# A 10000 x 10000 matrix product on one core: buffers as six raw, three rounded and three rest slots, two PSUM sets in turn, the loops written out

**Profile.** How to read it: one execution, slowest core, us unless ns; L and a number is a source line. 1 busy time by engine, 2 the same in 40 slices (tenths; PEclk the granted TensorE clock), 3 DMA queues, 4 the chain that set the end, 5 groups by cost and what they waited for, 6 DMA issues and landing times.

```text
span 1175.1 us, 14913 instructions
## 1 busy us (share of the span) xinstructions
PE 1125.3 (96%) x4998; PEld 920.2 (78%) x4998; DVE 959.1 (82%) x689; ACT 811.5 (69%) x551; POOL 35.1 (3%) x26
## 2 busy tenths in 40 slices
PE   6999999999999999999999999999999799999995
PEld 5888888878877778788778878888777688887784
DVE  5898888978877789887778889888687888877796
ACT  5676666766786677766857786677666766766684
POOL 0000000010000000200000011000000300000000
PEclk9999999999999999999999999999999999999998
DMA  9999999889999999999999999999999999999993
GB/s 358 403 380 394 355 373 345 325 318 361 377 347 349 362 382 362 359 349 353 345 370 380 389 361 338 357 360 359 372 362 346 354 353 354 350 352 373 365 368 114
DMA packets 68481, 416.40 MB, mean 354 GB/s; under 512 B 6752, under 2 KB 17008, under 8 KB 68048
## 3 DMA queue, kind: packets, MB, share of 16 engines
q1 hardware_dynamic: 68080, 415.44, 93.2%
q0 software_dynamic: 64, 0.07, 0.1%
q10 hardware_dynamic: 288, 0.13, 0.0%
HBM read 410.49 MB, written 5.12 MB: 354 GB/s over the span
## 4 chain that ended last, share of the span: by engine, by line
DMA 34%; PE 31%; DVE 15%; ACT 12%; issue 5%; SPq 3%; ACTq 0%; POOL 0%; DVEq 0%; POOLq 0%
DMA raw<-adj_T 33%; PE acc L563 30%; DVE lo L387 13%; ACT hi L268 10%; SPq L207 2%; PE aux L558 1%; ACT stage L316 1%; DVE hi L396 1%; DMA b_user_col<-b_user 1%; SPq L171 1%; DVE stats L431 0%; DVE hi L395 0%; SPq L204 0%; ACT stage L302 0%; DVE res L469 0%
## 5 line engine op out<-in xcount | busy, mean ns | idle before, releaser
L387 DVE TENSOR_TENSOR lo<-raw,hi 128x2000 fp32r<-128x2000 f32 x390 | 876.3, 2257 | 194.5 <-ACT hi L268 191.8
L268 ACT ACTIVATE hi<-raw 128x2000 fp32r<-128x2000 f32 (+1 forms) x395 | 738.7, 1878 | 329.8 <-DMA raw<-adj_T 280.6
L563 PE MATMUL acc<-hi,h_hi 128*128 128x512 f32 (+1 forms) x1580 | 432.0, 392 | 19.7 <-issue 9.1
L563 PE MATMUL acc<-lo,h_hi 128*128 128x512 f32 (+1 forms) x1580 | 431.0, 391 | 5.8 <-DVE lo L387 5.6
L563 PE MATMUL acc<-hi,h_lo 128*128 128x512 f32 (+1 forms) x1580 | 428.2, 389 | 0.0
L563 PEld LDWEIGHTS acc<-hi,h_hi 128*128 128x128 f32 x1580 | 294.5, 189 | 86.7 <-ACT hi L268 15.8
L563 PEld LDWEIGHTS acc<-lo,h_hi 128*128 128x128 f32 x1580 | 295.1, 188 | 77.1 <-DVE lo L387 17.9
L563 PEld LDWEIGHTS acc<-hi,h_lo 128*128 128x128 f32 x1580 | 297.4, 188 | 61.5
L257 POOL TENSOR_TENSOR res<-stage,res 128x512 f32<-128x512 f32 (+1 forms) x18 | 33.2, 1880 | 1125.8 <-ACT stage L302 1125.8
L558 PE MATMUL aux<-w_item,stage 128*128 128x128 f32 x158 | 23.5, 298 | 8.8 <-DMA w_user<-w_user_T 5.8
L558 PEld LDWEIGHTS aux<-w_item,stage 128*128 128x128 f32 x158 | 22.8, 212 | 10.2 <-DMA w_user<-w_user_T 5.8
(11 more groups left out here) (29 smaller groups left out, 52.2 us busy)
## 6 DMA issues: line engine op xcount, KB each, us to landing
raw<-adj_T SPq DMA_DIRECT2D x385, 1000.0 KB, 6.9
raw<-x_T SPq DMA_DIRECT2D x5, 1000.0 KB, 4.8
raw<-adj_T SPq DMA_DIRECT2D x5, 875.0 KB, 5.9
out<-stage SPq DMA_DIRECT2D x4, 960.0 KB, 8.2
stage<-item_T SPq DMA_DIRECT2D x3, 1024.0 KB, 8.7
raw<-adj_T SPq DMA_DIRECT2D x5, 250.0 KB, 4.5
stage<-item_T SPq DMA_DIRECT2D x1, 960.0 KB, 8.8
stage<-item_T SPq DMA_DIRECT2D x1, 768.0 KB, 9.1
```

The costliest lines, as they stand in the source:

```text
L268: act.activation(hi[0:rows, j, :], raw[0:rows, j, :], ACT.Copy).then_inc(hi_ready, 1)
L387: dve.tensor_tensor(lo[0:rows, j, :], raw[0:rows, j, :], hi[0:rows, j, :].bitcast(F32), ALU.subtract).then_inc(lo_ready, 1)
L563: return pe.matmul(acc[:, n, 0:WIDTH[n]], weights, moving[0:rows, j, n * BANK:n * BANK + WIDTH[n]], start=start, stop=stop)
```

**Starting point.**

| what | value |
|---|---|
| measured, median of 3 runs | 1184.95 us |
| the three runs | 1176.01, 1188.43, 1184.95 us |
| span of the profiled execution | 1175.1 us |
| PE busy, mean granted clock | 1125.3 us (96%), 0.993 |
| PEld / DVE / ACT / POOL busy | 920.2 / 959.1 / 811.5 / 35.1 us |
| data moved, mean rate | 416.40 MB, 354 GB/s |
| a 1 MB load of `raw`, issue to landing | 6.9 us (median of 385) |
| rounding one tile (ACT), its rest (DVE) | 1.88 us, 2.26 us |
| sixteen transposes of a group on PE | 1.91 us |
| tail step on PE | 1.17 us |

**Task.**

```python
# x, item_feat: (10000, 128) float32; adj: (10000, 10000) float32; W_*: (128, 128); b_*: (128,)
h = item_feat @ W_item.T + b_item
b = x @ W_user.T + b_user
y = x + relu(adj @ h + b)
out = (y - mean(y)) / sqrt(var(y) + 1e-5)      # over the 128 channels of each row
```

**Patch.** The twelve slots of 128 x 2000 become six of `raw`, three of `hi` and three of `lo`. A load waits for the `lo` of six steps earlier, a rounding for PE's step three earlier, a rest for PE's step three earlier. Step numbers run through all groups and slots are dealt by that number. The single accumulator and `aux` become two sets, `acc[0]` and `acc[1]`, used by the groups in turn: a group's transposes go back into its own set while the next group accumulates in the other. The first step of a group is then an ordinary step, and the last one waits for a whole `lo`. The relu, transposes, statistics, roots and normalising of a group go to given steps of the next, one bank or two tiles of 128 users in a step. All loops are written out.

```diff
-        raw = sb("raw", [P, SLOTS, GROUP_USERS])          # SLOTS = 4
-        hi = sb("hi", [P, SLOTS, GROUP_USERS], F32R)
-        lo = sb("lo", [P, SLOTS, GROUP_USERS], F32R)
+        raw = sb("raw", [P, RAWS, GROUP_USERS])           # RAWS, HIS, LOS = 6, 3, 3
+        hi = sb("hi", [P, HIS, GROUP_USERS], F32R)
+        lo = sb("lo", [P, LOS, GROUP_USERS], F32R)
...
-        acc = ctx.enter_context(nc.psum_tensor("acc", [P, BANKS, BANK], F32))
-        aux = ctx.enter_context(nc.psum_tensor("aux", [P, BANKS, BANK], F32))
+        acc = [ctx.enter_context(nc.psum_tensor(f"acc{i}", [P, BANKS, BANK], F32)) for i in range(2)]
...
+        def await_step(engine, s):
+            if s % STEPS == LAST_STEP:
+                engine.wait_ge(acc_done, (s // STEPS + 1) * BANKS)
+            else:
+                engine.wait_ge(step_done, s + 1 - s // STEPS)
...
+            def load(g, k):                                # SP
+                s, rows = g * STEPS + k, rows_of(k)
+                if s >= RAWS:
+                    sp.wait_ge(lo_ready, s - RAWS + 1)
...
+                sp.dma_start(raw[0:rows, s % RAWS, :], source).then_inc(raw_loaded[s % RAWS], 16)
...
-            with sp.Fori(1, GROUPS) as g:
-                load_start(g)
...
+            for g in range(1, GROUPS):
+                for k in range(STEPS):
+                    load(g, k)
+                    if k == STORE_AT:                      # 36
+                        sp.wait_ge(normed, g)
+                        store(g - 1, 0, SUBS)
...
+            def round_step(g, k):                          # ACT
+                s, rows = g * STEPS + k, rows_of(k)
+                if s >= HIS:
+                    await_step(act, s - HIS)
+                act.wait_ge(raw_loaded[s % RAWS], 16 * (s // RAWS + 1))
...
+                act.activation(hi[0:rows, s % HIS, :], raw[0:rows, s % RAWS, :], ACT.Copy).then_inc(hi_ready, 1)
...
-            with act.Fori(1, GROUPS) as g:
-                e = g - 1
-                for j in range(LAST_SLOT):
-                    act.wait_ge(step_done, g * COUNTED + (j - SLOTS + 2))
-                    round_tile(g, GROUP_START, j)
-                    if j == 0:
-                        relus(e)
...
+            for g in range(1, GROUPS):
+                e = g - 1
+                for k in range(STEPS):
+                    if RELU_AT <= k < RELU_AT + BANKS:     # 3
+                        take_relu(e, k - RELU_AT)
+                    if k == ROOT_AT:                       # 16
+                        take_root(slice(0, SUBS), g)
+                    if NORM_AT <= k < NORM_AT + SUBS // NORMS_A_STEP:   # 20, 2
...
+                        for s in range(first, first + NORMS_A_STEP):
+                            done = normalise(e, s)
...
+                    round_step(g, k)
...
+            for g in range(1, GROUPS):                     # DVE
+                for k in range(STEPS):
+                    if STATS_AT <= k < STATS_AT + BANKS:   # 10
+                        take_stats(g - 1, k - STATS_AT)
+                    if k == MERGE_AT:                      # 14
+                        dve.wait_ge(stats_taken, g * BANKS)
+                        merge_stats(0, HALF_SUBS)
...
+                    subtract_step(g, k)
...
-            def multiply_first_step(g):                    # PE
-                pe.wait_ge(lo_ready, g * COUNTED + 1)
-                for n in range(BANKS):
-                    if g is not FIRST_GROUP:
-                        pe.wait_ge(relu_done, g * BANKS + (n - BANKS + 1))
-                    multiply(n, 0, h_hi[:, 0, :], hi, start=True)
...
+                pe.wait_ge(hi_ready, s + 1)                # in multiply_step, the first step too
+                for n in range(BANKS):
+                    multiply(g, n, w_hi, m_hi, start=first)
+                for n in range(BANKS):
+                    multiply(g, n, w_lo, m_hi)
+                pe.wait_ge(lo_ready, s + 1)
+                for n in range(BANKS):
+                    done = multiply(g, n, w_hi, m_lo)
+                done.then_inc(step_done, 1)
...
-            with pe.Fori(1, GROUPS) as g:
-                multiply_first_step(g)
-                for k in range(1, LAST_STEP):
-                    if k == SLOTS:
-                        transpose_banks(g - 1)
-                    multiply_step(g, k)
-                multiply_last_step(g)
+            for g in range(1, GROUPS):
+                if g >= 2:
+                    pe.wait_ge(normed, g - 1)
+                for k in range(STEPS):
+                    if TRANSPOSE_AT <= k < TRANSPOSE_AT + BANKS:        # 6
+                        pe.wait_ge(y_ready, (g - 1) * BANKS + k - TRANSPOSE_AT + 1)
+                        transpose_bank(g - 1, k - TRANSPOSE_AT)
+                    multiply_step(g, k)
```

More of the change, by code:

```diff
@@ L40 @@
 WIDTH = [min(BANK, GROUP_USERS - n * BANK) for n in range(BANKS)]
+COLS = [slice(n * BANK, n * BANK + WIDTH[n]) for n in range(BANKS)]
 TAIL = 32
@@ L72 @@
 HALF_SUBS = SUBS // 2
[L75 to L80, removed]
+LAST_GROUP = GROUPS - 1
+RELU_AT = 3
+TRANSPOSE_AT = 6
+STATS_AT = 10
+MERGE_AT = 14
+ROOT_AT = 16
+SCALE_AT = 17
+NORM_AT, NORMS_A_STEP = 20, 2
+STORE_AT = 36
 def build(nc, adj_T, x_T, item_T, w_item_T, w_user_T, b_item, b_user, out):
@@ L124, in build @@
         item_loaded = [sem(f"item_loaded{i}") for i in range(2)]
-        raw_loaded = [sem(f"raw_loaded{j}") for j in range(SLOTS)]
+        raw_loaded = [sem(f"raw_loaded{j}") for j in range(RAWS)]
         ident_ready = sem("ident_ready")
@@ L167, in load_items @@
                              item_T[:, first * P:end * P]).then_inc(item_loaded[c % 2], 16)
[L169 to L198, removed]
+            def load(g, k):
+                s, rows = g * STEPS + k, rows_of(k)
+                if s >= RAWS:
+                    sp.wait_ge(lo_ready, s - RAWS + 1)
+                if k == X_STEP:
+                    source = x_T[g * P:(g + 1) * P, 0:GROUP_USERS]
+                else:
+                    first = ITEMS - TAIL if k == TAIL_STEP else (k if k < TAIL_STEP else k - 2) * P
+                    source = adj_T[g * ITEMS + first:g * ITEMS + first + rows, 0:GROUP_USERS]
+                sp.dma_start(raw[0:rows, s % RAWS, :], source).then_inc(raw_loaded[s % RAWS], 16)
@@ L200, in store @@
             def store(e, first, end):
                 whole = min(end, SUBS - 1)
-                rows = out[bass.ds(e * GROUP_USERS + first * P, (whole - first) * P), :]
+                rows = out[e * GROUP_USERS + first * P:e * GROUP_USERS + whole * P, :]
                 sp.dma_start(rows.rearrange("(s p) c -> p s c", p=P), norm[:, first:whole, :]
@@ L206, in store @@
                 if whole < end:
-                    sp.dma_start(out[bass.ds(e * GROUP_USERS + whole * P, SUB_USERS[whole]), :],
+                    sp.dma_start(out[e * GROUP_USERS + whole * P:(e + 1) * GROUP_USERS, :],
                                  norm[0:SUB_USERS[whole], whole, :]).then_inc(out_stored, 16)
             sp.dma_start(stage[:, 0, 0:BATCH * P], item_T[:, 0:BATCH * P]).then_inc(item_first_loaded, 16)
-            load(FIRST_GROUP, 0, 0)
+            load(0, 0)
             load_items(0, skip=BATCH)
-            for j in range(1, SLOTS):
-                load(FIRST_GROUP, 0, j)
+            for k in range(1, 4):
+                load(0, k)
@@ L236, in _ @@
-            e = GROUPS - 1
+            for k in range(4, STEPS):
+                load(0, k)
+                for c in range(2, CHUNKS):
+                    if k == c * CHUNK - 18:
+                        sp.wait_ge(h_psum_done, 4 * (c - 1))
+                        load_items(c)
+            for g in range(1, GROUPS):
[4 more added lines that the diff above has]
+                        store(g - 1, 0, SUBS)
@@ L252, in _, with add_residual @@
                                base=0, pattern=[[-1, P]], channel_multiplier=1).then_inc(ident_ready, 1)
[L254 to L261, removed]
+            def add_residual(e, n):
+                pool.wait_ge(relu_done, e * BANKS + n + 1)
+                pool.tensor_tensor(res[:, COLS[n]], relu[:, COLS[n]], res[:, COLS[n]], ALU.add).then_inc(y_ready, 1)
@@ L264, in _ @@
+            for e in range(LAST_GROUP):
+                for n in range(BANKS):
+                    add_residual(e, n)
+            add_residual(LAST_GROUP, 0)
+            add_residual(LAST_GROUP, BANKS - 1)
         @block.scalar
         def _(act):
[L266 to L285, removed]
-                for j in range(LAST_SLOT):
[L287 to L292, removed]
@@ L294, in round_h @@
-            def round_h(q, tiles=BATCH):
+            def round_step(g, k):
[3 more added lines that the diff above has]
+                act.wait_ge(raw_loaded[s % RAWS], 16 * (s // RAWS + 1))
+                if k == X_STEP:
+                    if g > 0:
+                        act.wait_ge(transposed, g * BANKS)
```

(230 more changed lines are left out.)

183 lines of the change are left out of this document (37 added, 146 removed).

**Effect.** The kernel now needs 3.8% less time.

The changed kernel takes 1139.13 us (median of 4 runs, 1138.63 to 1139.48) against 1181.18 us (4 runs, 1176.01 to 1188.43): a ratio of 0.9618, with a 95% interval of 0.957 to 0.9666, or 42 us less. The spread between runs went from 12 us to under 1 us.

The account below looks back on a forecast made before the run. The prediction took PE and the transfers to bind the kernel almost equally. It summed 12 us at the turn of the groups and 22 us in their body to 34 us off 1184.95, about 1151 us, between 1136 and 1174.

Parts of the forecast that it names:

- PE's least time for a group: Whole group on PE: 79 full steps of 2.71 us, tail step and transposes, 217.2 us at least.
- the turn of the groups: Between groups: removing PE's wait, four relus in a row and the loop's jump saves 3 us a group, 12 in all.
- the body: Steps within groups 1 to 4: six raw slots take load latency off the path, saving 22 us.
- the mechanism of the raw slots: Load, rounding and rest take 11.0 us against PE's 10.8 with four raw slots; six give 16.3 us.
- two thirds of the remaining 33 us: Share of the loss left after the turn that the change would recover within groups: 22 us.
- the 45 us that it counted as lost in groups 1 to 4: Groups take 228.4 us against PE's least 217.2, so 11.2 us a group are lost.
- can nearly keep up: Transfers in groups: PE would need 378 GB/s; they move 362, but reached 389 over 90 us in the first group.
- The rival that the prediction named: Full transfers and three rounded slots delay PE 3 us more a group, 1197 us; slower by over 1%: chance 0.05.
- PE's lead of two steps: Three rounded slots keep PE two steps ahead, 5.4 us, over the 4.1 us of ACT and DVE.

**Why the prediction came out as it did.**

**The cause.** The gain comes from the raw slots. With the changed kernel put back to four raw, four rounded and four rest slots, and everything else of the change kept, it took 1170.28 us, 31.2 us more than its 1139.13. With five raw, three rounded and three rest slots it took 1139.20. With the new slots but the ends of groups bunched and one PSUM accumulator again it took 1142.73, 42 us under the 1184.5 us of the kernel before, timed beside it. A raw slot is held from the issue of its load to the end of the rest: 6.9 us of load, 1.88 of rounding and 2.26 of rest, 11.0 us at the median and 11.6 to 13.4 in the rings that set the end with four slots. PE needs 10.9 us for four steps, so four slots set the pace themselves; five give 13.6 us and PE sets it.

A ring that is as long as PE's steps has nothing in hand for a late load. One such load comes in every group, as the queue that issues the loads also issues the store of the results. In the kernel before (SP's queue, then ACT, then PE; start, duration, in brackets the wait before):

```profile
590.65 4.88 SPq L207 DMA_DIRECT2D out<-stage  x1
595.99 27.26 SPq L171 DMA_DIRECT2D raw<-adj_T  x11
```

```profile
601.46 1.87 ACT L268 ACTIVATE hi<-raw 128x2000 fp32r<-128x2000 f32 x1 [3.77 <-DMA raw<-adj_T]
```

```profile
603.38 1.17 PE L563 MATMUL acc<-hi,h_hi 128*128 128x512 f32 x4 [1.46 <-ACT hi L268]
```

The store holds the queue for 4.88 us, the next load goes out behind it, and PE stands 1.46 us. Behind the stores of the other three groups it stands 1.0 to 1.4 us. In the changed kernel the stores of groups hold the queue 4.0 to 7.5 us, and PE stands nowhere in a group longer than 0.2 us. What the stores alone cost the kernel before was not measured.

**What bounds the kernel.** The prediction said that PE and the transfers bind almost equally, and put PE's least time for a group at 217.2 us. PE alone binds: groups take 218.7 us after the change, ACT waits 6.8 us in all for loads instead of 280.6, and the chain of waits is 95% PE. Of the 1.5 us above the least time about 1.1 are the step, which the prediction took at 2.71 us from one pair of passes: in the trace after, 59 steps from 500.45 to 661.19 us take 2.724 us each.

**The sum.** It counted 12 us for the turn of the groups and 22 us for the body, 34 us, and forecast 1151 us; 42 us went. The direction, the range (1136 to 1174 us) and the mechanism of the raw slots held, but both terms were mis-sized. Put back one at a time, four slots of each cost 31.2 us and the single accumulator with its relus in a row 4.1. So the body was counted at least 9 us too small and the turn 8 us too large, and that 34 came near 42 is in part luck: the two misses cancel. The two costs make 35 us; the other 7 fall to no single part.

- *The body, "two thirds of the remaining 33 us".* Of the 45 us that it counted as lost in groups 1 to 4, 38.4 went in the traces (913.3 us from the end of the first group to the end of the fourth behind it before, 874.8 after), and most of what is left is PE's own step. No row gave the two thirds: by the medians that the prediction used, the ring of 11.0 us is 0.2 us longer than four steps, and the rings that set the end with four slots were 0.7 to 2.5 us longer. The discount was for transfers that "can nearly keep up". They kept up in full: 376 GB/s in a stretch where they had moved 362 at a DMA share of 0.96. That share had been read as near a limit. At 0.98 the same queues moved 14 GB/s more.
- *The turn, 3 us a group for the wait, the relus and the loop's jump.* Undoing the two PSUM sets and the spread relus cost 4.1 us in all, 1 us a turn. The stop of 2.7 us that the prediction read there was not the wait for rest or relu, which had both been there for 3 us, but the jump. Writing out the loops of the kernel before cut PE's three stops at the turns from 2.3 to 4.1 us to at most 1.4 and gained nothing that can be measured (ratio 0.9984, interval 0.9941 to 1.0028): while the ring of four slots sets the pace, PE time saved in one place is waited for in another. The stops seen at the turn and the waits in the body were not two losses to be added but one pace seen in two places.

**The rival that the prediction named** was a slower kernel, 1197 us, if the transfers were already full at 362 GB/s and three rounded slots passed late loads and overfull DVE steps on to PE. Neither holds: the transfers moved 376 GB/s, and with three rounded slots and eight normalisings in a row the kernel took 1138.90 us. PE's lead of two steps was enough.

**What stays open.** With four slots of each the other parts of the change together may still be worth something: 1170.28 us against 1185.59 for the kernel before, timed beside it, a ratio between 0.9791 and 0.9968. With six, the spread ends and the two PSUM sets are worth 3.6 us. Which of them it is was not tried, nor four raw slots with three of the others. That the time of the run no longer varies (under 1 us of spread against 12) fits a ring that no longer hands a late load on, and the changed kernel with four slots of each and the kernel before with its loops written out varied by 15 and 17 us; that the late loads made this spread is not shown.

**What to carry to other kernels.**

Add up how long a buffer is held, from the issue of its load to its last reader, and divide by the step of the engine that should set the pace; if the quotient is near the number of slots, one slot more can be worth more than rearranging the work: here 31 us against at most 4. A slot of a buffer with slack (here the rounded and rest tiles) can pay for it. And before an idle stretch of the busiest engine is counted as a gain, look at whether a ring of transfers paces it: here stops of PE of 2.3 to 4.1 us at three turns were cut to 1.4 us or less, and no gain could be measured.

**What the runs showed of the hardware.**

The jump back of PE's long loop stopped it 2.3 to 4.1 us at three turns of the kernel before: with nothing but the loops written out, PE stood there 0, 1.4 (a wait for the rest) and 0.3 us. Behind two of the stops, of 2.32 and 4.08 us, the granted clock was low, as these stretches show (the stretch, its length, busy time of PE, PEld, DVE, ACT and POOL, granted clock, DMA share, GB/s):

```profile
704.00:708.00 4.00, 3.71 (x9) 2.94 (x10) 3.55 (x2) 3.93 (x3) 4.00 (x2) 0.57 0.63 256
...
935.00:938.00 3.00, 2.41 (x8) 1.90 (x9) 3.00 (x2) 1.45 (x2) 3.00 (x2) 0.75 0.82 296
```

0.57 and 0.75 are means over stretches in which the clock stood partly at 2.4 and partly at 1.2 GHz. Behind the stop of 2.68 us at the other turn it stayed at 1.00. In the changed kernel with four slots of each put back, the clock fell in the same way at five stops of 1.9 to 2.3 us, and not at one of 2.5 us; the length of a stop alone did not tell. The first of the five, and below it the changed kernel, which has no such stops:

```profile
352.40:356.40 4.00, 3.91 (x10) 3.17 (x11) 3.75 (x2) 2.90 (x3) 0.00 (x0) 0.57 1.03 414
```

```profile
25.00:1120.00 1095.00, 1093.94 (x4908) 904.82 (x4907) 942.43 (x588) 793.11 (x506) 49.97 (x16) 1.00 0.96 371
```

So a ring that lets PE stop can cost twice. By an estimate from the first row, 4 us at 0.57 lose 1.7 us, so five like it lose at most 8.6 of the 31 us that four slots cost.

POOL's adds became slower although they do the same work: 2.96 us each in the mean instead of 1.88; they now run beside a busy DVE. Timelines behind a turn (start and duration in us, line, operation, idle time before it): POOL before, POOL after, and DVE after:

```profile
475.24 1.30 POOL L257 TENSOR_TENSOR res<-stage,res 128x512 f32<-128x512 f32 x1
```

```profile
468.64 2.79 POOL L208 TENSOR_TENSOR res<-stage,res 128x512 f32<-128x512 f32 x1 [206.17 <-ACT stage L247]
```

```profile
468.02 2.24 DVE L326 TENSOR_TENSOR lo<-raw,hi 128x2000 fp32r<-128x2000 f32 x1 [0.45 <-ACT hi L228]
470.76 2.77 DVE L326 TENSOR_TENSOR lo<-raw,hi 128x2000 fp32r<-128x2000 f32 x1 [0.50 <-ACT hi L228]
```

Before, the add took 1.30 us while DVE stood idle from 474.14 to 477.13. After, it lasts until 471.43, 1.17 us beyond the end of DVE's rest at 470.26; the next rest starts inside it and takes 2.77 us instead of 2.24. They seem to go one after the other. By the Trainium skill, "SBUF — State Buffer", section "SBUF: two separate sides", a GpSimd instruction that reads SBUF and a VectorE instruction with two SBUF inputs hold a shared pair of ports by turns, each for a whole instruction; these times agree. It cost PE nothing: its passes beside these adds come back after 2.71 to 2.74 us, as elsewhere.
